# Attention scores on the two row halves of the array, smaller pieces of attention work, and earlier last logits

## The edit

Queries and keys share one buffer, `parts`, and one turned buffer, `qkT`, in which even heads lie in partitions 0 to 63 and odd heads in 64 to 127, with no zeros between; one transposing DMA for each tile and half replaces two. A score product is now two matmuls of 64 rows by 256 columns for one head, and the four matmuls of a step (two of each kind) alternate between the row halves. The lead of the maxima is 5 steps, not 4. Value products are eight blocks of two heads. Projections, value blocks, transposes and copies are set to other steps; `back` and `mb` change places in the rotation of the banks; normalising a batch moves from VectorE to GpSimd, as do the first zeros of `vx`. In the last full turn the logits and the routing stand one to two steps sooner.

```diff
-        qparts = [sb(f"qparts{u}", [P, 2, H, KROWS], BF16) for u in range(2)]
-        kparts = [sb(f"kparts{u}", [P, 2, H // 2, 4, KROWS], BF16) for u in range(2)]
-        qT = [sb(f"qT{u}", [P, H // 2, L], BF16) for u in range(2)]
-        kT = [sb(f"kT{u}", [P, H // 2, 2, L], BF16) for u in range(2)]
+        parts = [sb(f"parts{u}", [P, 2, 2, 2, H // 2, KROWS], BF16) for u in range(2)]
+        qkT = [sb(f"qkT{u}", [P, 2, 2, H // 4, L], BF16) for u in range(2)]
...
-        uses = ["qkv0", "qkv1", "back", "mb", "oT", "wo", "ma", "xT"]
+        uses = ["qkv0", "qkv1", "mb", "back", "oT", "wo", "ma", "xT"]
...
-        AHEAD = 4
+        AHEAD = 5
...
                 sp.dma_start_transpose(
-                    kT[u][:, pairs, :, s].rearrange("p r a s -> p (r a) s"),
-                    kparts[u][:, t, pairs].rearrange("p r q c -> p (r q c)")).then_inc(qk_turned[half][u], 16)
-                sp.dma_start_transpose(
-                    qT[u][:, pairs, s], qparts[u][:, t, heads, :].rearrange("p h c -> p (h c)")).then_inc(qk_turned[half][u], 16)
+                    qkT[u][:, half, :, :, s].rearrange("p q r s -> p (q r) s"),
+                    parts[u][:, t, half].rearrange("p q h c -> p (q h c)")).then_inc(qk_turned[half][u], 16)
...
+                def normalise_rows(t):
+
+                    pool.wait_ge(a_rstd, i + 4)
+                    g.tensor_scalar(xn2[:, v, t, :], x[:, 2 * (i + 3) + t, :], meanvar2[:, v, t, 0:1], rstd2[:, v, t:t + 1],
+                                    ALU.subtract, ALU.mult).then_inc(a_xn, 1)
...
-                    if n == 3 and T.f:
-                        act.wait_ge(pv_done, 4 * i)
+                    if n == 2 and T.f:
+                        act.wait_ge(pv_done, 8 * i)
...
-                    pair, t = k // 2, k % 2
-                    v_.tensor_reduce(negmax[:, w, t, h0 + 2 * pair:h0 + 2 * pair + 2], sbank[k % 2][:].rearrange("p (a s) -> p a s", a=2),
+                    v_.tensor_reduce(negmax[:, w, :, h0 + k], sbank[(h0 + k) % 2][:].rearrange("p (t s) -> p t s", t=2),
                                      AX.X, ALU.max, negate=True).then_inc(s_reduced, 1)
...
-                    if i == B - 1 and n == 11:
+                    if i == B - 1 and n == 9:
                         choose(1, 0)
-                    if i == B - 1 and n == 14:
+                    if i == B - 1 and n == 13:
                         weigh(1, 0)
                         place(1, 0)
...
-                    if n == (6 if i == -1 else 10) and T.nx:
-                        normalise_batch()
-                    if n == 13 and T.f:
+                    if n == 12 and T.f:
                         add_attention()
...
-                    pair, t = k // 2, k % 2
-                    mm(sbank[k % 2][:], qT[w][:, h0 + pair, t * P:(t + 1) * P],
-                       kT[w][:, h0 + pair, :, :].rearrange("p a s -> p (a s)")).then_inc(s_filled, 1)
+
+                def score_part(b, half, k, t):
+
+                    rows, at = slice(k % 2 * KROWS, (k % 2 + 1) * KROWS), H * b + HH * half + k
+                    ins = mm(sbank[at % 2][:, t * L:(t + 1) * L], qkT[b % 2][rows, half, 0, k // 2, t * P:(t + 1) * P], qkT[b % 2][rows, half, 1, k // 2, :])
+                    if t:
+                        ins.then_inc(s_filled, 1)
...
-                    for k in range(2):
-                        ins = mm(stbank[st_bank(i, h)][:, k * L:(k + 1) * L], kT[u][:, h // 2, h % 2, k * P:(k + 1) * P], qT[u][:, h // 2, :])
-                    ins.then_inc(st_filled, 1)
-
-                def values(b, k):
-
-                    if k == 0:
+
+                def score_t_part(h, k):
+
+                    rows, half, r = slice(h % 2 * KROWS, (h % 2 + 1) * KROWS), h // HH, h % HH // 2
+                    ins = mm(stbank[st_bank(i, h)][:, k * L:(k + 1) * L], qkT[u][rows, half, 1, r, k * P:(k + 1) * P], qkT[u][rows, half, 0, r, :])
+                    if k:
+                        ins.then_inc(st_filled, 1)
+
+                def values(b, m):
+
+                    if m == 0:
                         pe.wait_ge(vx_ready, b + 1)
                         if b >= 1:
                             pe.wait_ge(pv_copied, b)
-                    pe.wait_ge(exp_done, H * b + 4 * k + 4)
-                    f_, s2 = k // 2, k % 2
+                    pe.wait_ge(exp_done, H * b + 2 * m + 2)
+                    f_, s2 = m // 4, m // 2 % 2
                     for c in range(2):
-                        for g in range(4):
-                            h = 4 * k + g
+                        for h in (2 * m, 2 * m + 1):
+                            g = h % 4
                             ins = mm(pvbank[32 * g:32 * g + 32, f_ * L:(f_ + 1) * L], vx[b % 2][:, c, h, :],
                                      probs[:, h % 8, c * L:(c + 1) * L], start=(s2 == 0 and c == 0), stop=(s2 == 1 and c == 1))
                     ins.then_inc(pv_done, 1)
...
                 for n in range(H):
+                    unit = T.unit(n)
+                    if unit:
+                        scores(*unit)
+                        score_part(*unit, 0)
                     if T.e:
                         scores_t(n)
-                    if T.unit(n):
-                        scores(*T.unit(n))
+                        score_t_part(n, 0)
+                    if unit:
+                        score_part(*unit, 1)
+                    if T.e:
+                        score_t_part(n, 1)
...
-                    if i == B - 1 and n in (8, 10, 11):
-                        logits(1, (8, 10, 11).index(n))
-                    if i == B - 1 and n == 14:
+                    if i == B - 1 and n in (7, 8, 9):
+                        logits(1, n - 7)
+                    if i == B - 1 and n == 13:
                         count(1, 0)
...
-                    if n == 3 and T.pr and i >= 0:
-                        project(0)
-                    if n == 3 and T.f:
-                        values(i - 1, 3)
-                    if n == 3 and T.pr and i >= 0:
-                        project(1)
-                    if n == 4 and T.f:
-                        turn_back()
+                    if n in (0, 2) and T.f:
+                        values(i - 1, 6 + n // 2)
+                    if n in (1, 3) and T.pr and i >= 0:
+                        project(n // 2)
...
                     if n == 6 and T.e:
                         values(i, 0)
+                    if n in (6, 8, 10, 12, 14) and T.e:
+                        values(i, n // 2 - 2)
+                    if n == (4 if i == B else 7) and T.f:
+                        turn_back()
...
-                    if n == 10 and T.e:
-                        values(i, 1)
-                    if n == 12 and T.f:
+                    if n == 11 and T.f:
                         project_out()
-                    if n == (13 if i == -1 else 14) and T.m:
+                    if n == 13 and T.m:
...
-                    if n == 15 and T.e:
-                        values(i, 2)
```

More of the change, by code:

```diff
@@ L226, in build, with by_half @@
         HH = H // 2
-        AHEAD = 4
+        AHEAD = 5
         def part_at(u, t, q, rows):
[L231 to L237, removed]
+            return parts[u][:, t, :, q, :, rows]
+        def by_half(a_):
+            return a_.rearrange("p (f h d) -> p f h d", f=2, d=DH)
         class Turn:
@@ L257, in early, with work_of @@
                 return c if 0 <= c < CHUNKS - 1 else None
+        def work_of(name):
+            return work[uses.index(name) % 2]
         def st_bank(i, h):
@@ L279, in turn_rows @@
                 u, s = b % 2, slice(t * P, (t + 1) * P)
-                pairs, heads = slice(half * HH // 2, (half + 1) * HH // 2), slice(half * HH, (half + 1) * HH)
                 sp.wait_ge(part3, 2 * b + t + 1)
@@ L385, in _ @@
             for u in range(2):
-                g.memset(kparts[u][:].bitcast(F32), 0.0).then_inc(consts_set, 1)
+                g.memset(vx[u][:], 0.0).then_inc(consts_set, 1)
             for c in range(CHUNKS):
@@ L391, in _ @@
             pool.wait_ge(consts_set, 4)
-            pool.wait_ge(buffers_cleared, 4)
+            pool.wait_ge(buffers_cleared, 2)
             for u in range(2):
@@ L407, in split_max @@
                     m = negmax[:, w, :, h0:h0 + HH]
-                    mc = [qparts[w][:, :, h0:h0 + HH, MCOL + k] for k in range(3)]
+                    mc = [parts[w][:, :, half, 0, :, MCOL + k] for k in range(3)]
                     st.link(g.tensor_copy(mc[0], m))
@@ L417, in clear_max_parts @@
                         pool.wait_ge(filled["mb"], i + 1)
-                    g.memset(qparts[u][:, :, :, MCOL:MCOL + 3], 0.0)
+                    for t in range(2):
+                        g.memset(part_at(u, t, 0, slice(MCOL, MCOL + 3)), 0.0)
                 def rotate(t):
@@ L429, in remainder @@
                         cols = slice(q * D, (q + 1) * D)
```

(116 more changed lines are left out.)

3 lines of the change are left out of this document (removed).

## The computation

```python
x = x + 0.5 * ffn(layernorm(x))      # x: 8 batches x 256 tokens x 128
x = x + attn(layernorm(x))
x = x + 0.5 * ffn(layernorm(x))

def attn(x):                          # 16 heads of 8
    q, k, v = heads(x @ W_q.T), heads(x @ W_k.T), heads(x @ W_v.T)
    q, k = rope(q), rope(k)
    w = softmax(q @ k.T / sqrt(8))
    return (w @ v).reshape(...) @ W_o.T

def ffn(x):                           # a shared SwiGLU of 256, and one of 8 routed experts
    logits = x @ gate_w.T
    top_id, score = argmax(logits), sigmoid(max(logits))
    return swiglu(x, shared) + swiglu(x * score, expert[top_id])
```

## The kernel as it stood

| | |
|---|---|
| device time, median of 3 | 338.64 us |
| the profiled execution: its time, its span | 341.69 us, 339.8 us |
| TensorE busy | 281.6 us (83%) |
| VectorE busy | 215.8 us (64%) |
| ScalarE busy | 175.9 us (52%) |
| GpSimd busy | 159.3 us (47%) |
| chain that ended last | PE 49%, DVE 17%, issue 10%, POOL 8% |
| row maxima (line 873), 128 instructions | 82.8 us, 682 ns each |
| exponentials (line 608), 128 instructions | 72.7 us, 607 ns each |
| idle of TensorE ahead of the 512-column score products, ended by the transposing DMA | 8.0 us |

### Profiler output for the unedited kernel

The page is one execution under the profiler, slowest core; times in us unless marked ns, Lnnn a source line. Parts: engine busy times, 40 slices in busy tenths (PEclk is TensorE's granted clock), DMA queues, the critical chain, the costliest instruction groups (busy, mean ns, idle before and its releaser), DMA issues.

```text
span 339.8 us, 6120 instructions
## 1 busy us (share of the span) xinstructions
PE 281.6 (83%) x1872; PEld 169.7 (50%) x1890; DVE 215.8 (64%) x605; ACT 175.9 (52%) x426; POOL 159.3 (47%) x310
## 2 busy tenths in 40 slices
PE   0799948999950788999999899989999968999960
PEld 0675526666630244454545454445574726566640
DVE  6865241445643898897979798989947453433342
ACT  6136112554444058696878786866767221444520
POOL 6435710466869237362727273631203753255560
PEclk9999987999987579999999999999999978999995
DMA  6992162002109672829273728172000124210145
GB/s 177 205 361 99 54 161 35 35 39 71 40 31 199 127 139 48 141 51 137 48 123 66 139 45 141 37 151 5 2 2 23 34 69 109 79 41 39 48 127 167
DMA packets 72783, 30.98 MB, mean 91 GB/s; under 512 B 56272, under 2 KB 70352, under 8 KB 72496
## 3 DMA queue, kind: packets, MB, share of 16 engines
q1 hardware_dynamic: 70256, 25.46, 35.5%
q0 software_dynamic: 2496, 5.13, 4.1%
HBM read 10.29 MB, written 7.71 MB: 53 GB/s over the span
## 4 chain that ended last, share of the span: by engine, by line
PE 49%; DVE 17%; issue 10%; POOL 8%; another core or an unknown queue 5%; DMA 4%; ACT 4%; SPq 1%; POOLq 0%; DVEq 0%; ACTq 0%
PE bank L1040 42%; DVE negmax L873 8%; POOL y_by_token L379 6%; PE bank L1218 2%; DMA xs<-y_by_token 2%; PE bank L1049 2%; DMA y_by_token<-ys,xg 2%; PE bank L1174 1%; DMA x<-in_x 1%; DVE rs L890 1%; DVE xn L682 1%; DVE stats L692 1%; PE bank L1158 1%; DVE sh L786 1%
## 5 line engine op out<-in xcount | busy, mean ns | idle before, releaser
L873 DVE TENSOR_REDUCE negmax<-bank 128x2 f32<-128x512 f32 x128 | 82.8, 682 | 13.8 <-PE bank L1040 7.5
L608 ACT ACTIVATE probs<-bank 128x512 f32<-128x512 f32 x128 | 72.7, 607 | 14.9 <-PE bank L1040 13.8
L379 POOL DMA_INDIRECT y_by_token<-ys,xg x46 | 44.8, 975 | 54.6 <-DVE ys L840 29.7
L1040 PE MATMUL bank<-kT,qT 128*128 128x512 bf16 x110 | 45.1, 413 | 11.5 <-DMA qT<-qparts 8.0
L1040 PE MATMUL bank<-qT,kT 128*128 128x256 bf16 x256 | 49.9, 278 | 1.3 <-ACT probs L608 0.7
L370 POOL DMA_INDIRECT xs_sorted<-xs,slot x32 | 32.0, 999 | 35.6 <-DVE slot L766 15.0
L1040 PE MATMUL bank<-rgu,xgT 128*128 x92 | 47.3, 596 | 0.7 <-ACT xgT L578 0.7
L837 DVE TENSOR_TENSOR rh<-rsg,bank 128x256 f32<-128x256 f32 x46 | 19.3, 419 | 41.7 <-ACT rsg L586 39.5
L1040 PE MATMUL bank<-xnT,shgu 128*128 128x512 f32 x64 | 35.3, 697 | 3.7 <-issue 3.2
L586 ACT ACTIVATE rsg<-bank 128x256 f32<-128x256 f32 x46 | 17.6, 383 | 37.3 <-PE bank L1040 36.2
L1040 PE MATMUL bank<-probs,vx 128*32 128x256 f32 x512 | 34.1, 385 | 0.9 <-DVE negmax L873 0.3
(11 more groups left out here) (119 smaller groups left out, 458.9 us busy)
## 6 DMA issues: line engine op xcount, KB each, us to landing
rgu<-in_rgu SPq DMA_DIRECT2D x1, 2048.0 KB
xg<-xs_sorted SPq DMA_DIRECT2D x6, 258.0 KB, 4.8
xs_sorted<-xg SPq DMA_DIRECT2D x1, 1483.5 KB, 14.7
xg<-xs_sorted SPq DMA_DIRECT2D x6, 193.5 KB, 3.9
x<-in_x SPq DMA_DIRECT2D x4, 256.0 KB, 5.1
rdn<-in_rdn SPq DMA_DIRECT2D x1, 1024.0 KB
xs<-y_by_token SPq DMA_DIRECT2D x8, 128.0 KB, 3.1
xs<-y_by_token SPq DMA_DIRECT2D x4, 256.0 KB, 3.4
```

The costliest lines, as they stand in the source:

```text
L379: g.indirect_dma_start(y_dram, bass.IndirectOffsetOnAxis(ap=xg[:, j, D:ROW].bitcast(U32), axis=0), ys[:, j, :], None, bounds_check=N + SLO ...
L608: a.activation(probs[:, h % 8, :], stbank[st_bank(i, h)][:], ACT.Exp, scale=float(DH) ** -0.5).then_inc(exp_done, 1)
L873: v_.tensor_reduce(negmax[:, w, t, h0 + 2 * pair:h0 + 2 * pair + 2], sbank[k % 2][:].rearrange("p (a s) -> p a s", a=2), AX.X, ALU.max, ne ...
L1040: return t_.matmul(o_, l, r, start=start, stop=stop, **k)
```

## Timing with the edit

Run time went up by 2.8%.

The changed kernel took 349.31 us (median of 10 runs, 347.42 to 351.34) against 339.78 us for the kernel before in the same sessions (median of 10): ratio 1.0281, 95% interval 1.0241 to 1.032. It is 9.5 us slower. The profiled execution has a span of 346.6 us; that of before, 339.8 us, was itself one of its longer runs (341.69 us).

A forecast was written before the change was run, and what follows sets the result against it. TensorE was taken to bound the attention turns: 16.4 us each, 0.8 less, times eight gives 6.4 us, plus 1.2 from the start, near 331 us. Range 322 to 344 us.

The forecast's parts named there:

- the earlier logits: Last full turn: routing logits moved sooner were called off the path by most of their lead and counted as nothing.
- the sum for TensorE: Attention turn: TensorE would need 14.2 to 16.3 us in even pieces, with VectorE and ScalarE below it; turn taken as 16.4.
- the halves of the array run side by side: Score products in an attention turn: overlapping array halves would cut them from 7.0 to 3.5 us.
- the rival that they don't: Score products: no overlap keeps 7.0 us, turn about 18.3 us, kernel about 346 us; any slower result had chance 0.30.
- The value blocks: Attention turn: eight two-head blocks of about 0.9 us replace four of 1.01, taking 7.2 us, 3.2 more.
- The changes of shape: Attention turn: some 20 more array shape changes, each about 0.1 us, would cost TensorE up to 2 us.
- These other pieces: Attention turn: transposes and projections on TensorE, estimated at 3.5 us.
- The longer lead of the maxima: Attention turns: one more step of lead should hide the wait for split maxima, 1.4 us in three turns.
- Spreading the pieces: Attention turn: even pieces would remove bursts that hold up the scores, put at 2.7 us of the turn.
- The sooner start: Start of the kernel: one transpose per tile and half, not two, should bring the first scores about 1.2 us earlier.
- Normalising on GpSimd: Attention turn: VectorE gives 2 x 0.375 us of normalising to GpSimd and falls to about 14.1 us.

## Review

### Why the prediction was wrong

The forecast was 331 us, between 322 and 344; the kernel took 349.31 us, 9.5 us more than before.

**The main cause is TensorE's clock in the last full turn, which the forecast didn't look at.** From 248 to 266 us the changed kernel's TensorE works without a gap at a granted clock of 0.53, nearly all of it at the 1.2 GHz level; the kernel before runs the same work at 1.00. With the last batch's routing logits, and the choice, sigmoid, weighing and counting behind them, put back to their old steps, and nothing else, the clock stayed at 1.00 there, the same pieces took 14.35 us in place of 21.85, the first product of the last feed-forward part began 7.1 us sooner, and the kernel took 343.12 us: 6.2 of the 9.5 us. The forecast said the earlier logits are off the path by most of their lead and counted nothing for them. They are off it as a wait. As neighbours of the other work they are not: this is the term that was put at nothing. The forecast also had a way to a slower kernel, 346 us, by halves of the array that don't overlap. The time came out near that, but by another way, which the forecast didn't name.

**What the engine did before the fall.** From 242 us on no score products for the maxima are left in that turn, so each step had two matmuls of 64 rows with no partner on the other half; every second step had a value block on half of the column groups, and three steps running had fp32 logits of 8 columns. The other runs show: value blocks of two heads in the kernel before left the clock at 1.00; sooner logits in the kernel before brought a fall of some 3.5 us; in the changed kernel, blocks of four heads shortened the fall from 17 to 7 us; blocks of four with the later logits had one of 13 us. The place of the logits is shown to decide it in the changed kernel as it stands, and no single piece is shown to decide it everywhere. Which of the light pieces weighs most stays open; giving the 64-row scores a partner in that turn wasn't tried. The Trainium skill's page "TensorE: Matmul & The Clock Gate", section "What's actually happening", says that the clock gate is set by how busy TensorE has recently been. By the profile's busy time this trace doesn't bear that out: the engine was busy for 8.00 of the 8.00 us ahead of the fall (240 to 248 us) and for 18.00 of 18.00 us while the clock was down, and the measurement decides.

**The turns gained nothing: 17.30 us against 17.20, where 16.4 was forecast.** The step that failed is the sum for TensorE, 14.2 to 16.3 us; it came to 16.96.

- That the halves of the array run side by side was right, and the rival that they don't was wrong. The size was off: 3.5 us for a turn's scores, where a step between other pieces took 0.32 us, 5.0 in all.
- The value blocks were foreseen at 7.2 us and took 7.0. Their number is what they cost: in the kernel before, splitting the blocks lengthened a turn by 3.9 us, four times 0.99. In the changed kernel, with blocks of four again, a turn took 16.1 us: without the small blocks the rest of the change does shorten a turn, by 1.1 us. But the kernel took 340.74 us even so, for the clock fell in its last full turn as well, for some 7 us.
- The changes of shape were named as up to 2 us, and then a turn near the top of the sum was called 16.4. They cost about 1.4 in the scores (14 stretches, 0.1 each) and more in the other pieces: the output projection went from 0.44 to 0.65 us. These other pieces took 4.9 us where 3.5 was estimated; in the kernel before they took about 4.0 by starts, so some 0.5 was missing from the estimate and 0.9 came with the change. The Trainium skill's page "TensorEngine Tiling (Array Packing)", section "Key Properties", says that a change of tiling mode drains the engine; this trace agrees, with 0.32 us for a step of scores between other pieces and 0.22 for one that follows another step of scores.
- The longer lead of the maxima did hide the wait for their split parts: 1.4 us in three turns before, nothing after. Spreading the pieces was to save TensorE's idle time, and did: of 17.30 us, 0.34 are idle. Added work filled what was saved.

**The rest.** In the last full turn TensorE is the limit even at full clock: with the logits put back it was busy for all 14.50 us, and the shared product still came 2.9 us later than in the kernel before, which is most of what remains of the 9.5 us. The sooner start was real and was lost: the first maximum began at 107.06 us instead of 110.63, but VectorE's cosine product of a later rotation began at 139.88 us instead of 139.93. Normalising on GpSimd took 0.80 us for each tile, not 0.375, off the path.

### What to carry to other kernels

When a change makes matmuls smaller, add up the engine's starts and not its columns: a block on half of the column groups takes as long as one on all four, and each change of shape cost some 0.1 us here. Before light matmuls are moved or a tail is packed, look at the granted clock of that stretch and at what would stand next to them; TensorE can be busy all the time and still be granted half its clock. A part that is put back after such a change has to be measured with the others, for two repairs that brought the time down to 341 and to 343 us alone gave 341 us together.

### What the runs showed of the hardware that was not expected

- The granted clock was 0.53 over 18 us in which TensorE was busy without a gap, and 0.50 over 13 us with blocks of four heads and the later logits. Runs of one kernel differ in it: with blocks of four heads in the last batch alone, one run took 345.82 us with a mean clock of 0.924, another 341.23 us with 0.947.
- Two value blocks of two heads on different column groups, issued one right behind the other, take together as long as one alone. The last full turn of the changed kernel has both (16 instructions in 1.01 us, and 8 in 0.99 us):

```profile
239.69 1.06 PE L1037 MATMUL bank<-probs,vx 128*32 128x256 f32 x8
240.68 0.40 PE L1037 MATMUL bank<-qkT 64*128 64x256 bf16 x4
...
243.81 1.08 PE L1037 MATMUL bank<-probs,vx 128*32 128x256 f32 x16
244.82 0.39 PE L1037 MATMUL bank<-qkT 64*128 64x256 bf16 x2
```
